# Order of the first weight loads in an eight-core transformer layer, and v products two token tiles behind the transposes

**Trace summary.** How to read it: one execution, slowest core, us unless ns; L and a number is a source line. 1 busy time by engine, 2 the same in 40 slices (tenths; PEclk the granted TensorE clock), 3 DMA queues, 4 the chain that set the end, 5 groups by cost and what they waited for, 6 DMA issues and landing times.

```text
span 1309.6 us, 24080 instructions; the slowest of 8 cores (1303.0 to 1309.6 us)
## 1 busy us (share of the span) xinstructions
PE 1230.8 (94%) x8070; PEld 498.6 (38%) x8070; DVE 799.3 (61%) x1120; ACT 603.9 (46%) x775; POOL 246.2 (19%) x388
## 2 busy tenths in 40 slices
PE   1999999999999999989999999999999999999975
PEld 0443333333333332233444444444444444444431
DVE  3565557699776774665467556656755775566430
ACT  1363878888787887822312322333133123223320
POOL 4331010111102111301212211220222122112102
PEclk9999999999999999998999999999999999999997
DMA  9999999976888878423575656557455655655453
GB/s 200 273 299 191 299 288 339 284 243 209 225 256 228 242 253 276 139 81 73 137 170 127 152 155 150 133 140 172 137 141 137 171 133 146 155 149 133 131 151 113
DMA packets 202824, 243.15 MB, mean 186 GB/s; under 512 B 92480, under 2 KB 166336, under 8 KB 202704
## 3 DMA queue, kind: packets, MB, share of 16 engines
q1 hardware_dynamic: 196128, 222.41, 60.4%
q0 software_dynamic: 5520, 14.99, 6.5%
q10 hardware_dynamic: 1056, 4.19, 1.0%
HBM read 212.38 MB, written 16.91 MB: 175 GB/s over the span
## 4 chain that ended last, share of the span: by engine, by line
PE 86%; DMA 6%; DVE 3%; ACT 2%; issue 2%; POOL 1%; SPq 0%; POOLq 0%; DVEq 0%; ACTq 0%
PE ps_g L679 16%; PE ps_u L682 16%; PE ps_dn L694 16%; PE ps_sm L582 8%; PE ps_s L615 8%; PE ps_o L638 7%; DMA x_sb<-x 6%; PE ps_den L641 4%; PE ps_s L620 4%; PE ps_pj L650 4%; PE ps_v L566 2%; ACT gu_i L1085 0%; DMA wd_sb<-wd_q 0%; ACT p_sb L1031 0%; DVE xn_bf L734 0%
## 5 line engine op out<-in xcount | busy, mean ns | idle before, releaser
L1031 ACT ACTIVATE p_sb<-ps_s 128x1024 bf16<-128x1024 f32 (+1 forms) x320 | 279.9, 901 | 50.1 <-PE ps_s L620 39.7
L679 PE MATMUL ps_g<-wg_sb,xq_fm 128*128 128x512 fp8e4 x1024 | 243.5, 381 | 10.0 <-DMA xq_fm<-xq_tm 7.8
L694 PE MATMUL ps_dn<-wd_sb,gq_fm 128*128 128x512 fp8e4 x1024 | 238.5, 382 | 13.9 <-ACT ob L1091 12.3
L682 PE MATMUL ps_u<-wu_sb,xq_fm 128*128 128x512 fp8e4 x1024 | 242.7, 380 | 0.0
L1079 ACT ACTIVATE g_act<-ps_g,rsg 128x512 bf16<-128x512 f32 x128 | 86.8, 681 | 296.2 <-PE ps_u L682 295.9
L875 DVE TENSOR_TENSOR gu<-g_act,ps_u 128x512 f32<-128x512 bf16 x128 | 87.5, 684 | 218.8 <-ACT g_act L1079 218.3
L694 PEld LDWEIGHTS ps_dn<-wd_sb,gq_fm 128*128 128x128 bf16 x1024 | 100.1, 98 | 137.8 <-issue 19.8
L679 PEld LDWEIGHTS ps_g<-wg_sb,xq_fm 128*128 128x128 bf16 x1024 | 99.5, 98 | 134.0 <-issue 17.3
L682 PEld LDWEIGHTS ps_u<-wu_sb,xq_fm 128*128 128x128 bf16 x1024 | 100.3, 98 | 121.9 <-issue 1.6
L615 PE MATMUL ps_s<-oT,k_sb 64*64 64x512 bf16 (+3 forms) x1280 | 121.8, 369 | 5.1 <-ACT p_sb L1031 2.1
L638 PE MATMUL ps_o<-p_sb,v_sb 128*64 128x512 bf16 (+3 forms) x640 | 120.5, 373 | 4.0 <-ACT osb L1038 3.8
(11 more groups left out here) (117 smaller groups left out, 1165.7 us busy)
## 6 DMA issues: line engine op xcount, KB each, us to landing
wd_sb<-wd_q SPq DMA_DIRECT2D x128, 512.0 KB, 4.4
chunk<-wuT SPq DMA_DIRECT2D x44, 512.0 KB, 6.1
chunk<-wdT SPq DMA_DIRECT2D x40, 512.0 KB, 5.5
chunk<-wgT SPq DMA_DIRECT2D x32, 512.0 KB, 11.1
chunk_more<-wdT SPq DMA_DIRECT2D x24, 512.0 KB, 18.3
chunk_more<-wuT SPq DMA_DIRECT2D x20, 512.0 KB, 23.7
x_sb<-x SPq DMA_DIRECT2D x16, 512.0 KB, 13.4
chunk_q<-wgT SPq DMA_DIRECT2D x16, 512.0 KB, 16.1
```

The source lines that it names most:

```text
L679: E.matmul(ps_g[k % 2][:], xq_fm[:, t % 2, kc, :], wg_sb[:, kc, k * 512:(k + 1) * 512], start=(kc == 0), stop=(kc == 7))
L682: mm = E.matmul(ps_u[k % 2][:], xq_fm[:, t % 2, kc, :], wu_sb[:, kc, k * 512:(k + 1) * 512], start=(kc == 0), stop=(kc == 7))
L694: mm = E.matmul(ps_dn[:, fh * 512:(fh + 1) * 512], gq_fm[:, kc, :], wd_sb[:, pi % 4, kc - 4 * i, fh * 512:(fh + 1) * 512], start=(kc == 0) ...
L1031: E.activation(p_sb[:, gg % 3, :, 0:n], ps_s[gg % 2][:, :, 0:n], AF.Exp, scale=1.0).then_inc(a_exp, 1)
```

**Old kernel.**

| what | value |
|---|---|
| time, median of 3 executions | 1309.17 us (lowest 1307.14) |
| profiled execution | 1311.11 us, its slowest core spans 1309.6 us |
| TensorE busy | 1230.8 us, 94% of the span |
| VectorE, ScalarE, GpSimd busy | 799.3, 603.9, 246.2 us |
| chain that ended last | 86% TensorE, 6% loads of x tiles, 3% VectorE |
| first slice of 32.7 us | TensorE busy 1 tenth, DMA engines 9 tenths or more, 200 GB/s |

**Reference program.**

```python
def layer(x, ...):                        # x: 8 x 2048 x 1024, float32
    z = layernorm(x)
    q, k, v = split(z @ W_w.T + W_b, 3)   # 16 heads of 64
    a = q @ k.T / sqrt(1024) + rpb[rel_idx]       # causal, relative position bias per head
    y = layernorm(z + (softmax(a) @ v) @ proj_w.T + proj_b) * ln_g + ln_b
    x = x + layernorm(y)
    z = layernorm(x)                      # 1024 -> 4096 -> 1024, ternary weights, 8-bit activations
    f = bitlinear(silu(bitlinear(z, w_gate)) * bitlinear(z, w_up), w_down)
    return x + layernorm(f)
```

**Modification.** The v weights are issued first on GpSimd's queue, and the q and k weights of pair 0 follow them. The small matrix `j_in` and the bias table are issued after token tile 6, the q and k weights of pair 1 after token tile 9, and the four bias loads of pairs 0 and 1 after token tile 11 instead of after token tile 15. TensorE makes the v product of token tile t - 2 after the transposes of tile t, where it was t - 4, and VectorE keeps it after normalizing tile t + 1. The setting of the scaled q bias moves by one tile. No transfer and no arithmetic is added or dropped.

```diff
@@ gpsimd_program
             E.dma_start(out=id_bf[:], in_=id_in).then_inc(l_id, 16)
-            load_qk(0)
             for kc in range(8):
                 E.dma_start(out=wv_bf[:, kc, :], in_=wvT[kc * 128:(kc + 1) * 128, :]).then_inc(l_wv, 16)
-            E.dma_start(out=j_bf[:], in_=j_in).then_inc(l_j, 16)
-            E.dma_start(out=rpb_dram, in_=rpbmt).then_inc(l_rpb, 16)
-            load_qk(1)
+            load_qk(0)
...
                 E.tensor_tensor(nbx[:, t:t + 1], nbx[:, t:t + 1], rsx[:, t:t + 1], OP.mult).then_inc(p_rsx, 1)
+                if t == 6:
+                    E.dma_start(out=j_bf[:], in_=j_in).then_inc(l_j, 16)
+                    E.dma_start(out=rpb_dram, in_=rpbmt).then_inc(l_rpb, 16)
+                if t == 9:
+                    load_qk(1)
+                if t == 11:
+                    E.wait_ge(l_rpb, 16)
+                    load_bias(0)
+                    load_bias(1)
...
-            E.wait_ge(l_rpb, 16)
-            load_bias(0)
-            load_bias(1)
             mask_bias(0)
@@ tensor_program
-                if t >= 4:
-                    values(t - 4)
+                if t >= 2:
+                    values(t - 2)
             small(6)
             small(7)
-            for t in range(NT - 4, NT):
+            for t in range(NT - 2, NT):
                 values(t)
@@ vector_program
-                if t == 2:
+                if t == 3:
                     E.wait_ge(l_const, 32)
...
-                if t >= 5:
-                    keep_values(t - 5)
-            for t in range(NT - 5, NT):
+                if t >= 3:
+                    keep_values(t - 3)
+            for t in range(NT - 3, NT):
                 keep_values(t)
```

**Outcome.** New time over old: 1.0050, so close to no change.

With the change the kernel takes 1315.78 us (median of 6 executions, lowest 1314.06), and the kernel before took 1309.47 us (median of 6, lowest 1307.14): a ratio of 1.0050 with a 95% interval of [1.0035, 1.0065]. It is half a per cent slower, outside the range that was forecast. Every ratio here is one of mean times, and executions in which one die ran at a lower clock than the other are left out of the ratios and of the medians of the experiments.

A forecast was written before the change was run, and what follows sets the result against it. The prediction took the first stage as bound by x tiles at the DMA engines' pace and by TensorE, and attention by TensorE. Gain 6.9 - 1 = 6 us gave 1303 us, between 1298 and 1309.

The forecast's parts named there:

- its 6.9 us: First-stage tail after the last transposes: loses two of its four v products, 13.83 / 4 x 2 = 6.9 us.
- where TensorE was idle, before 34 us: First stage: the two v products taken from the tail run in TensorE's idle time before 34 us.
- v products start about ten microseconds earlier: First stage: v weights no longer queue behind q and k, and tile 0 needs no wait for tile 4.
- The term of 1 us: First stage: bias loads of 1.06 MB ahead of the last x tile cost about 1 us, 4.4 us if all delayed it.
- a way to the other side: First stage: bias loads delay x tiles 4.4 us, late v weights stall VectorE some 5 us; 1311 us, no separate chance given.

**Why the prediction was wrong.**

**The main cause.** The two v products taken from the tail had no free place to go ahead of it, so the time saved at the end was lost before it. The tail did lose its 6.9 us, but the statistics of the last x tile, tile 15, started 10.0 us later (97.1 us instead of 87.1 us, medians of the cores); what is left of the two, about 3 us, is the delay of attention, 119.9 us instead of 116.7 us. The forecast put the two products "where TensorE was idle, before 34 us". But no v product could start before 32.8 us in either order: the last v weight landed at 38.6 us before and at 32.8 us after the change. The q and k weights had landed at 15.5 us in the old order, yet their first products need four token tiles and stand behind the transposes of a fifth, and that tile was normalized only at 32.4 us. The slowest core of the kernel before shows both, the load of the q and k weights (issued at 2.3 us, 13.5 us to land) and the transposes that its products stood behind:
```profile
L429 POOL DMA_DIRECT2D wqk_bf<-wqk x1: 559/559/559, 2.3 to 2.3; - x1
DMA to landing us min/median/max: 13.5/13.5/13.5
...
30.71 1.01 PE L555 MATMUL ps_tr<-id_bf,xn_bf 128*128 128x128 bf16 x8 [10.75 <-DVE xn_bf L734]
33.42 1.01 PE L555 MATMUL ps_tr<-id_bf,xn_bf 128*128 128x128 bf16 x8 [1.70 <-DVE xn_bf L734]
```
So TensorE's first large product started at 33.5 us before and at 33.1 us after, and from then on it was idle for only 3.8 us before the change. The room was at most 0.4 + 3.8 us and not 6.9 us, even if nothing else went wrong. With the lag of two tiles alone and the old order of loads TensorE started its products at 38.3 us and never paused; tile 15 came 8.1 us later, and attention started at 117.9 us, where it was 116.7 us before. With the weights of v, q and k preset, every byte still loaded and the bias loads issued late, the same short tail brought the start of attention from 117.6 to 107.9 us and the kernel to 1303.45 us, a ratio of 0.9956 [0.9931, 0.9981] to the kernel before. The kernel before with preset weights was not run, so how much of that it would gain with the longer tail is not shown.

**The step that failed.** The forecast said that v products start about ten microseconds earlier, since their weights no longer queue behind those of q and k, and that the delay of the x tiles costs about 1 us of the 6.9 us. The v products started 6.5 us earlier, 39.55 to 33.06 us in the median, still too late for the idle time ahead of 34 us, and in exchange the q,k products fell from 33.5 to 42.8 us. The term of 1 us measured 10.0 us at tile 15. Leading its own queue did not put the v weights ahead of the x tiles, which SyncE issues at the same time: on the slowest core the last v weight landed at 32.87 us, and over 18 to 36 us the DMA engines were full at 226 GB/s. The Trainium skill says, on the page "DMA: Bandwidth & Descriptors", section "Queues, rings and completion order", that each DMA engine takes turns between the queue rows it has work for; the landing time here agrees, though no run measured the turns.

**What made it slower.** With the whole change the load of the last x tile is issued 5.0 us later in the median, 77.5 us instead of 72.4 us, and takes 19.6 us instead of 14.3 us to land. Attention starts 3.2 us later in the median of the cores and 5.4 us later on the last core. One step at a time, in medians: the lag of two tiles alone adds 1.2 us, the other loads in new order change it by -0.3 us, and the bias loads ahead of the last x tiles add 2.3 us. The forecast had about 1 us for these 1.06 MB. With them late, TensorE's idle time falls from 6.0 to 2.9 us. These shares are not settled: each median is from one profiled execution, the cores of one execution differ by up to 8 us, and the experiments ran on two chips while the kernel before was traced once. The times do not size the bias loads either: with only the bias loads put back late the ratio was 1.0033 [1.0005, 1.0061], which overlaps that of the whole change, 1.0050 [1.0035, 1.0065]. Between its first large product and the last v product TensorE was also busy for 79.2 us instead of 77.0 us. The transposes of two more tiles stand behind the start, and the granted clock of that stretch was 0.98 on seven of the eight cores, where it was 1.00 on seven of eight before.

**What was right.** The tail did shrink by 6.9 us (13.83 to 6.92 us), and the rest of the kernel passed the difference on: 1191.2 us from the first scores to the end, 1192.5 us before. The forecast also described a way to the other side, in which the x tiles come later by the bias loads and by a stall, and that did happen. That way named the stall of VectorE behind late v weights. It is real: the DMA share falls to 0.42 for 8 us and tile 8 is asked for 9.7 us later. Its 4.4 us for the bias loads and 5 us for the stall add up to nearly the 10.0 us that were measured at tile 15, but by luck, since the shares are others. With the bias loads put back late tile 15 came only 2.2 us earlier. With the lag alone tile 8 was asked for even later, at 47.6 us, and TensorE had no idle time at all. With the v products started after tile 4 the stall was gone (tile 8 at 31.0 us), tile 15 still came at 96.1 us, and attention at 118.7 us: TensorE then waited for the weights of q and k until 38.9 us instead.

**What the old order had right.** With q and k first, their weights were there long before tile 4 was transposed, and TensorE had two products to make, from 33.5 to 39.5 us, while the last v weights still came in until 38.6 us. With v first and the old lag of four tiles the first product moved from 33.5 to 38.9 us, attention from 116.7 to 124.3 us, and the kernel ran at a ratio of 1.0056 [1.0034, 1.0078].

**What to carry to other kernels.**

Work moved out of a tail is only won if the engine has idle time where it goes: find the engine's first large instruction and its idle time from there to the end of the stage, since their sum of start, work and idle time is the end, and the most that a reordering inside can win is the idle time plus an earlier start. What set the start here was when the first operands were ready under a full DMA load: an x tile in the old order, the v weights in the new one. Being first in one queue said little about that while another queue was full too. A transfer taken out of the opening has to land somewhere; put ahead of the last tiles of a stream, it delays that tile: in these medians the bias loads delayed tile 15 by 2.2 us.

**What was not expected of the hardware.**

Fewer idle microseconds of TensorE did not follow from an earlier start. The whole change starts its products at 33.1 us, idles 6.0 us and ends them at 118.2 us; the lag alone, with the old loads, starts at 38.3 us, idles not at all and ends them at 116.2 us (medians). The first 16 matmuls after a long wait also take longer: on the slowest core 5.83 us after 16.13 us of idle time, where 16 in a running stream take 3.45 us. The granted clock reads 1.00 over these 5.83 us, so it does not show why.
